# Splitting the broadcast of B and C in a state-space scan into two buffers and two DMA queues

**Trace summary.** One profiled execution on the slowest core, in us unless ns is written; L12 is line 12 of the kernel. 1 busy time (PEld: TensorE's weight loads), 2 busy tenths in 40 slices (PEclk: granted clock), 3 DMA queues, 4 the chain that ended last, 5 costly groups with the idle time before them and its releaser, 6 DMA issues.

```text
span 9505.5 us, 43730 instructions; the slowest of 8 cores (9370.8 to 9505.5 us)
## 1 busy us (share of the span) xinstructions
PE 3669.7 (39%) x16480; PEld 1977.7 (21%) x16480; DVE 4786.5 (50%) x1407; ACT 1378.1 (14%) x1158; POOL 104.1 (1%) x125
## 2 busy tenths in 40 slices
PE   3885545410000000004344343353353329484756
PEld 2774444410000000001111111121121103131322
DVE  1210000046788777779788797797792222222222
ACT  0111111112222222222112111121120000000000
POOL 0000000000000000000000000000000000000000
PEclk9977777655555555557676676676676669797978
DMA  6334322221101111110211201202202027484754
GB/s 94 109 111 120 115 115 102 116 79 35 35 4 31 35 35 35 35 18 18 58 22 35 57 9 49 57 1 56 58 0 69 31 69 134 94 142 95 128 108 91
DMA packets 172701, 620.35 MB, mean 65 GB/s; under 512 B 37678, under 2 KB 54958, under 8 KB 145374
## 3 DMA queue, kind: packets, MB, share of 16 engines
q1 hardware_dynamic: 51758, 390.86, 13.6%
q0 software_dynamic: 120736, 226.70, 13.4%
HBM read 546.41 MB, written 168.43 MB: 75 GB/s over the span
## 4 chain that ended last, share of the span: by engine, by line
DVE 45%; DMA 34%; PE 16%; issue 2%; ACT 1%; another core or an unknown queue 1%; DVEq 0%; SPq 0%; ACTq 0%; POOLq 0%
DVE h_b L102 24%; DVE dBu L102 12%; DMA bcc<-bcc 9%; DMA wr<-WrT 9%; DVE y_acc L102 6%; PE PP L490 6%; PE PP L874 2%; PE PP L382 2%; DMA u_b<-u_sp 2%; DMA d_b<-d_sp 2%; PE PP L437 1%; DMA du_b<-du_sp 1%; PE PP L397 1%; PE PP L695 1%; DMA du_sp<-du_b 1%
## 5 line engine op out<-in xcount | busy, mean ns | idle before, releaser
L614 PE MATMUL PP<-y_acc,sid 128*128 128x512 f32 x2048 | 1198.3, 750 | 3999.8 <-DVE y_acc L102 3999.8
L102 DVE TENSOR_TENSOR_SCAN h_b<-dAb,dBu 128x4112 f32<-128x4112 f32 x256 | 2233.6, 8725 | 33.7 <-DVE dBu L102 4.8
L102 DVE TENSOR_TENSOR dBu<-du_b,bcc 128x4096 f32<-128x4096 f32 x256 | 1132.9, 4425 | 1022.2 <-DMA du_b<-du_sp 920.6
L614 PEld LDWEIGHTS PP<-y_acc,sid 128*128 128x128 f32 x2048 | 488.9, 246 | 4708.7 <-issue 4708.7
L102 ACT ACTIVATE dAb<-d_b,A_bc 128x4096 f32<-128x4096 f32 x256 | 950.6, 3713 | 1227.9 <-DMA du_b<-du_sp 1113.9
L874 PE MATMUL PP<-ue,wr 128*128 128x512 bf16 x4096 | 926.3, 389 | 217.0 <-DVE ue L102 115.1
L490 PE MATMUL PP<-xib_b,wdt 128*128 128x256 bf16 x4096 | 560.5, 301 | 563.0 <-DMA u_b<-u_sp 478.9
L102 DVE TENSOR_TENSOR du_b<-d_b,u_b 128x4096 f32<-128x4096 f32 x16 | 70.8, 4425 | 1081.9 <-ACT d_b L102 1081.9
L490 PEld LDWEIGHTS PP<-xib_b,wdt 128*128 128x128 bf16 x4096 | 438.8, 107 | 654.5 <-issue 567.4
L102 DVE TENSOR_TENSOR y_acc<-h_b,bcc 128x4096 f32<-128x4096 f32 x128 | 566.5, 4426 | 13.7 <-DVE h_b L102 0.5
L874 PEld LDWEIGHTS PP<-ue,wr 128*128 128x128 bf16 x4096 | 404.7, 100 | 740.3 <-issue 289.4
(11 more groups left out here) (93 smaller groups left out, 1804.2 us busy)
## 6 DMA issues: line engine op xcount, KB each, us to landing
wr<-WrT POOLq DMA_DIRECT2D x64, 2048.0 KB, 15.3
u_sp<-u_b SPq DMA_DIRECT2D x20, 2048.0 KB
u_b<-u_sp SPq DMA_DIRECT2D x20, 2048.0 KB
d_sp<-d_b SPq DMA_DIRECT2D x16, 2048.0 KB
du_sp<-du_b SPq DMA_DIRECT2D x16, 2048.0 KB
d_b<-d_sp SPq DMA_DIRECT2D x16, 2048.0 KB
du_b<-du_sp SPq DMA_DIRECT2D x16, 2048.0 KB
bcc<-bcc SPq DMA_DIRECT2D x16, 2048.0 KB
```

The lines of the kernel that those rows point to most:

```text
L102: inst = fn(*a, **k)
L614: cT.inc(te.matmul(PP[:, zb * 512:(zb + 1) * 512], sid128[:], y_acc[:, zb * 512:(zb + 1) * 512], start=(n == 0), stop=(n == NST - 1)), 1 i ...
```

**Starting point.**

| quantity | value |
|---|---|
| time, median of 2 runs | 9513.09 us (9459.46 to 9566.72) |
| profiled execution, its own time | 9506.99 us |
| its span on the slowest core (core 1) | 9505.5 us |
| spans of all cores | 9370.8 to 9505.5 us |
| VectorE busy | 4786.5 us (50%) |
| TensorE busy | 3669.7 us (39%) |
| ScalarE busy | 1378.1 us (14%) |
| chain that ended last: VectorE, DMA, TensorE | 45%, 34%, 16% |
| in that chain: DMA `bcc<-bcc` | 9% |
| scan stage, first `bcc` load to last y | 1986.3 to about 7132 us |
| VectorE idle before dBu = du * B, ended by the load of `du_b` | 920.6 us in 15 times |

**Reference program.**

```python
BC = xi @ W_xproj
Bm, Cm = jnp.split(BC, 2, axis=-1)          # 16 states each
delta = jax.nn.softplus(xi @ W_dt + b_dt)
A = -jnp.exp(A_log)
def step(h, inp):                            # h: 16 states x 2048 channels
    u_i, d_i, B_i, C_i = inp
    dA = jnp.exp(d_i[:, None, :] * A[None, :, None])
    h = h * dA + d_i[:, None, :] * B_i[:, :, None] * u_i[:, None, :]
    y_i = jnp.sum(h * C_i[:, :, None], axis=1)
    return (h, y_i)
```

**Modification.**

`bcc` becomes two buffers of 16 KB per partition, `Bb_b` and `Cb_b`, each filled by its own row read and seven doubling copies. The B chain stays on `sy` and the C chain goes to `ge`. The order on `sy` becomes `du_b`, B chain, `d_b`, and it begins when the last dBu of the chunk is done, instead of the last operation of the chunk. C isn't loaded for chunks that don't use it. ScalarE waits for `d_b`, VectorE's first dBu for `du_b` and B, and its first y for C.

```diff
-        bcc = sbB("bcc", [128, 2 * NST * TA], F32)
-        Bbc = bcc[:, 0:NST * TA]
-        Cbc = bcc[:, NST * TA:2 * NST * TA]
+        Bb_b = sbB("Bb_b", [128, NST * TA], F32)
+        Cb_b = sbB("Cb_b", [128, NST * TA], F32)
+        Bbc = Bb_b[:]
+        Cbc = Cb_b[:]
+
+        def bchain(q, ctr, buf, r0, win):
+            ctr.inc(q.dma_start(
+                out=buf[0:1, :].rearrange("o (n t) -> o n t", n=NST),
+                in_=bc_hbm[r0:r0 + NST, win * TA:(win + 1) * TA][None]), 16)
+            for k in [1, 2, 4, 8, 16, 32, 64]:
+                q.wait_ge(ctr.sem, ctr.n)
+                ctr.inc(q.dma_start(out=buf[k:2 * k, :], in_=buf[0:k, :]), 16)
...
             if ch == 0:
+                cS.inc(sy.dma_start(out=du_b[:], in_=du_sp[0]), 16)
+                bchain(sy, cS, Bb_b, 0, 0)
+                ld_S = cS.n
                 cS.inc(sy.dma_start(out=d_b[:], in_=d_sp[0]), 16)
-                cS.inc(sy.dma_start(out=du_b[:], in_=du_sp[0]), 16)
-                cS.inc(sy.dma_start(
-                    out=bcc[0:1, :].rearrange("o (n t) -> o n t", n=2 * NST),
-                    in_=bc_hbm[0:32, 0:TA][None]), 16)
-                for k in [1, 2, 4, 8, 16, 32, 64]:
-                    sy.wait_ge(cS.sem, cS.n)
-                    cS.inc(sy.dma_start(out=bcc[k:2 * k, :], in_=bcc[0:k, :]), 16)
-                ld_S = cS.n
+                d_S = cS.n
...
             ve.wait_ge(cS.sem, ld_S)
-            se.wait_ge(cS.sem, ld_S)
+            se.wait_ge(cS.sem, d_S)
...
                     if zmm_T:
                         ve.wait_ge(cT.sem, zmm_T)
+                    if n == 0:
+                        ve.wait_ge(cL.sem, cb_L)
                     cV.inc(ve.tensor_tensor(y3, h3[:, :, 1:TAp], cview, ALU.mult))
...
             if ch + 1 < NCH:
-                sy.wait_ge(cV.sem, cV.n)
-                cS.inc(sy.dma_start(
-                    out=bcc[0:1, :].rearrange("o (n t) -> o n t", n=2 * NST),
-                    in_=bc_hbm[0:32, (ch + 1) * TA:(ch + 2) * TA][None]), 16)
-                for k in [1, 2, 4, 8, 16, 32, 64]:
-                    sy.wait_ge(cS.sem, cS.n)
-                    cS.inc(sy.dma_start(out=bcc[k:2 * k, :], in_=bcc[0:k, :]), 16)
+                sy.wait_ge(cV.sem, dufree_V)
+                cS.inc(sy.dma_start(out=du_b[:], in_=du_sp[ch + 1]), 16)
+                bchain(sy, cS, Bb_b, 0, ch + 1)
+                ld_S = cS.n
                 sy.wait_ge(cA.sem, dfree_A)
                 cS.inc(sy.dma_start(out=d_b[:], in_=d_sp[ch + 1]), 16)
-                sy.wait_ge(cV.sem, dufree_V)
-                cS.inc(sy.dma_start(out=du_b[:], in_=du_sp[ch + 1]), 16)
-                ld_S = cS.n
+                d_S = cS.n
+                if ch + 1 >= NRE:
+                    ge.wait_ge(cV.sem, cV.n if real else dufree_V)
+                    bchain(ge, cL, Cb_b, NST, ch + 1)
+                    cb_L = cL.n
```

More of the change, by code:

```diff
@@ L548, in emit @@
         ld_S = 0
+        d_S = 0
         ld_L = 0
+        cb_L = 0
         dfree_A = 0
```

**After the run.** Faster: a run takes 4.7% less time than it did.

| | before | after |
|---|---|---|
| median of all runs timed together | 9477.17 us (10 runs) | 9056.06 us (11 runs) |
| ratio of after to before | | 0.9533, 95% interval 0.9494 to 0.9572 |
| span of the profiled execution, slowest core | 9505.5 us (core 1) | 9054.7 us (core 6) |
| scan stage, first scan to end of last y, mean of 8 cores | 5092.4 us | 4650.2 us |
| VectorE busy | 4786.5 us | 4786.3 us |

The change made the kernel 4.7% faster: 0.0467 times 9477 is 443 us, with 406 to 480 by the interval (the two medians differ by 421). The forecast was 9100 us (415 us), with a range of 8990 to 9240. VectorE does the same work in the same time; what fell is its idle time between chunks, and the scan stage alone became 442 us shorter.

What follows compares the result with a forecast made beforehand. VectorE idling between chunks behind one queue's serial transfers was taken as the bound. Savings of 190 us (early transitions), 20 (first load), 190 (real transitions) and 15 (into the real half) sum to 415: 9100 us, range 8990 to 9240.

Steps and rivals of the forecast that it cites:

- Where the time is bound: Scan stage: VectorE has no gap inside a chunk; it stands still between chunks while one queue works transfer by transfer.
- The early start: Reload between chunks: starts at the last dBu's end, not after the scan; part of 27 us saved per early transition.
- Half-size copies: Copies on SyncE's queue: half the bytes, 6.8 us instead of 11.9 to 64 partitions; B chain 33 us of 51.
- No C where it isn't read: Early chunks: no separate size given; counted within halving the copies' bytes, with the B chain at 33 us of 51.
- C beside B in the real half: Transitions between real chunks: 14 us for sharing wires, 69 instead of 96, 27 saved seven times, 190 us.
- C just in time: Real chunks: C starts 13 us after B, is needed only after the first scan, so should just be in time.
- The way to the other side: GpSimd's queue delays each real chunk's first y some 50 us, copies bound by count: 9420 us, within 2%, chance 0.06.
- The order: Path between early chunks: du_b 7.7, B 33, d_b 9.6, then exp and carry about 4: 55 us instead of 82.
- The first load: First load of the scan stage: without the early start, saves about 20 us.

**Why the prediction was right.**

The scan works through 16 chunks: 8 early ones that only build up the state, and 8 real ones that also give an output. The main cause: between two chunks VectorE's next scan waits for a row of transfers, each of which waits for the one ahead. The change starts that row earlier, makes its copies half as large, and takes the copies of C out of it. From the end of a chunk's last dBu to the next scan, the time fell from 80.5 to 52.7 us between early chunks and from 97.1 to 63.9 between real ones, mean of 8 cores. Seven of each and 15.6 us for the one transition between the halves are 443 us. The kernel's measured gain is 443 us as well (ratio 0.9533, interval 0.9494 to 0.9572, so 406 to 480 us); that the two agree to the microsecond is chance.

The parts can be stacked, each kernel adding one thing to the last, by the length of the scan stage:

| step | scan stage, us | step, us |
|---|---|---|
| kernel before | 5092 | |
| order du_b, copies, d_b | 5105 | +13 |
| B and C as two chains of half-size copies on two queues, C in all chunks | 4937 | -168 |
| C not loaded where it isn't read | 4852 | -85 |
| reload from the last dBu on, not from the chunk's end | 4650 | -202 |

A step's share belongs to this order of stacking. The second queue by itself, taken out of the finished change, was worth 127 us of the stage.

- **Where the time is bound.** The prediction said that VectorE has no gap inside a chunk and that only the transitions count. That held: VectorE's busy time stayed at 4786 us and the stage's change equals the change of its 15 transitions.
- **The early start.** Forecast: the reload moves forward by one scan in the early half, and by scan and y in the real half, 8.8 and 13.4 us. With this alone put back the kernel took 9219.5 us, 190 us more by the ratios, and the distances grew by 9.2 and 18.8 us. The second is larger than forecast, because the early start also takes B's small copies out of the company of C's: with C's chain starting 7.4 us ahead of B's, B's took 45.0 us, and with C's starting 5.9 us behind 39.0.
- **Half-size copies.** Forecast: 33 us in place of 51. A line between a copy of 8 KB and one of 32 KB a partition gave the last copy, 0.57 of its old time, and a larger fixed part of the small copies was put on top by estimate. Measured: 32.3 us against 50.5, 0.64 of it; the copy to 64 partitions took 6.77 us where the line gave 6.8, and the first one 2.13 us, where it was 2.66 in the kernel before, 0.8 of it. With the 32 KB copies put back in the early half alone, the distance went from 52.7 to 71.4 us and the kernel was 129 us slower (0.0136 of 9454). The Trainium skill, page "DMA: Bandwidth & Descriptors", section "Anatomy of one DMA — SWDGE (gpsimd) path", puts a fixed part of about 2.0 us into every transfer that GpSimd issues; B's are issued by SyncE. The first copy of the B chain, one partition, took 2.13 us, so the fixed part looks alike here. By that page's fit, 2.0 us plus bytes over 436e3, the last copy of 1 MB would take an estimated 4.4 us; it took 6.77, and the measurement decides.
- **No C where it isn't read.** The prediction counted this within the halving. Loading a useless C chain beside B between early chunks lengthened the distance by 11.8 us, from 61.9 to 73.7, in a kernel whose reload starts at the chunk's end. So of the 18 us that halving saves in a transition, 12 would have been paid back, had C merely been moved to the other queue.
- **C beside B in the real half: the term that was mis-sized.** The prediction gave B and d_b 14 us for company, 69 in place of 96, and so 27 us saved seven times. Measured were 63.9 in place of 97.1: 33 us saved seven times; 7 x 33.2 is 232 us, 42 more than the 190 of the forecast. The company cost 11.2 us and not 14 (63.9 against 52.7), the path without company was 52.7 us and not 55, and the old distance was 97.1 and not 96; seven times these three make the 42 us. With the C chain left out between real chunks the distance was 56.2, so 7.7 of the 11.2 are the C copies, and the rest is left to the store of g_b and the loads of u_b and sres_b. The old distance had its own company, too. In its chain the last two 32 KB copies took longer in the real half than in the early one (6.80 and 11.89 us there), beside the loads of u_b and sres_b:

```profile
4612.93 12.64 DMA bcc<-bcc
...
4625.69 15.70 DMA bcc<-bcc
```

- **C just in time.** The prediction had the C chain start 13 us after B and land just before the first y. It landed 6 us before (4361.6 and 4367.60), and no first y waited. The 13 us are true of the reload's start; the B chain itself, behind du_b, starts only 5.9 us ahead of C's. With the C chain on the same queue behind d_b each first y waited about 25 us, and the kernel took 106 us more than the change (ratio 0.9645).
- **The way to the other side.** The prediction feared that the C chain on GpSimd's queue would make each first y wait some 50 us, and that the copies are bound by their count. It was a close call on the first: the C chain took 54 us and had 6 to spare. The second is refuted: with the same number of copies the chain took 50.5 us for 32 KB a partition and 32.3 for 16 KB.
- **The order.** In the forecast's path, with du_b first and d_b last, about 4 us of exp and carry stand where dBu's 4.4 us stood. The order alone measured 1.0018 (0.9987 to 1.0049), nothing.
- **The first load.** Forecast 20 us. The kernel before took 80.9 us from its first load of this stage to its first scan (1962.45 to 2043.35), the kernel after 59.7 (1919.63 to 1979.37): 21 us, and 20.5 as the mean of 8 cores.

The sum of the forecast was 415 us, the result 443. By the traces the terms that the forecast named came to 463 us, 442 in the scan stage and 21 in the first load, so part of its closeness is luck: something went the other way elsewhere. As the mean of 8 cores the scan stage became 442 us shorter, the time up to the first scan 13 us shorter, although the first load in it saved 20.5, and the stretch behind the scan stage 21 us longer (2378 and 2399 us). On the slowest core, the stretch behind the scan stage took 2413 us after and 2374 before. These rows, of the kernel before and then of the kernel after, give the stretch, its length, the busy time of each engine, the granted clock, the DMA share and GB/s:

```profile
7132.00:9506.00 2374.00, 1324.32 (x5488) 542.10 (x5488) 568.08 (x462) 50.78 (x34) 67.10 (x75) 0.79 0.49 96
```

```profile
6642.00:9055.00 2413.00, 1386.04 (x5488) 555.37 (x5487) 567.61 (x461) 50.78 (x34) 65.19 (x75) 0.76 0.49 95
```

The same number of matmuls was busy for 62 us longer at a granted clock of 0.76 instead of 0.79. Two different cores of two executions are compared here. In the same execution of the kernel after, cores 0 and 1, with a granted clock of 0.79 and 0.78, took 2369 and 2375 us, as such cores of the kernel before did, and the other six, at 0.74 to 0.76, took 2401 to 2413; two cores of the kernel before, at 0.77, took 2401 and 2403. So the length of this stretch goes with the granted clock. Other kernels with the new scan stage had it at 2367 us (no C between real chunks) and 2374 us (32 KB copies in the early half) at a mean of 0.78. Whether the change has a part in the lower clock of this execution is not shown.

**What to carry to other kernels.**

When an engine stands still between tiles for a row of transfers that wait for one another, its idle time is their sum. Start that row at the last read of the buffer it fills, not at the end of the tile, and put only what the next tile needs first into it; here 202 and 168 + 85 us. A second queue takes work off the row (127 us of the stage here), but the two rows still slow each other: the B chain of 32 us took 39 to 45 us beside another, so a transfer that nobody reads is paid for even on an idle queue. Let the row that is waited for first have the head start. Swapping which load comes last gives nothing when an operation of the same length hangs on either.

**What the runs showed of the hardware that was not expected.**

- A chain of doubling copies doesn't grow with its bytes in every step. With 32 KB a partition the copies from 1, 2, 4, 8, 16, 32 and 64 partitions took 2.67, 4.14, 6.70, 7.54, 7.44, 6.77 and 11.89 us (the kernel with the order alone): from 4 to 32 partitions the bytes rise eightfold and the time hardly. The Trainium skill, page "DMA: Bandwidth & Descriptors", section "Why a DMA increments its semaphore by 16 and not by 1", has a copy split over at most 16 engines, the largest number that divides the outermost dimension of both sides. A copy of 2 partitions would by that run on 2 engines and one of 16 on 16, which fits copies that stay near 7 us from 4 to 16 partitions, and less well the 4.14 us from 2 and the 6.77 us from 32, twice the bytes of the one from 16. No run here shows the engines of a single copy.
- Two chains on two queues slow each other although each moves little. The B chain took 32.3 us alone, 39.0 with the C chain starting 5.9 us behind it, and 44.7 to 45.0 with the C chain starting 7.4 to 7.5 us ahead of it. The Trainium skill, page "Trainium Kernel Development and Optimization", section "Key Constraints", says that the queues of SyncE, ScalarE and GpSimd share the same 16 DMA engines and that issuing from several at once "only saves the sequencer's issue time". The first half agrees with these numbers. The second is too strict here, where the program makes each queue wait for every landing: the second queue was worth 106 us by the ratios.
